# Factors of four tiles ahead of the rest, first loads on one queue, and another order for the last tile's second choice

## The chip, the cores and the metric

One core of one Trainium2 chip runs the kernel as a single launch. The metric is the device time of a run in microseconds (us), taken as the median of several runs. Five engines work from instruction streams of their own and wait for each other by semaphores: PE (TensorE, matmuls and transposes; PEld is its weight load), DVE (VectorE), ACT (ScalarE), POOL (GpSimd) and SP (SyncE, which here only starts transfers). ACT and POOL start transfers too.

## The reference, cut to what matters

```python
# x: 1354 x 256, adj: 1354 x 1354; 8 experts, hidden 512, two experts for a row
h = layernorm(x)
q, k, v = h @ Wq.T + bq, h @ Wk.T + bk, h @ Wv.T + bv
x = x + softmax(q @ k.T / 16 + 2 * adj) @ v
h = layernorm(x)
probs = softmax(h @ router_w + router_b)
gates = zeros(1354, 8), with each row's two largest probs kept
t = h @ w1[e] + b1[e]
y[e] = (silu(t @ wg[e] + bg[e]) * (t @ wv[e] + bv[e])) @ w2[e] + b2[e]
x = x + sum over e of gates[:, e] * y[e]
```

## The kernel before, in words

**Tiles.** The 1354 rows stand in 11 tiles of 128 (TILES); the last one, tile 10, has 74 rows (LAST). PER is 4, the number of tiles in a bank of PSUM, and GROUPS are tiles 0 to 3, 4 to 7 and 8 to 10. Float32 operands are split into a high part (made by ACT, as a copy to a shorter type) and a rest (made by DVE or POOL, by a subtraction), and each product takes three matmuls (`product`, L1007).

**Start.** SP loads x in the three groups, with the last tile's 74 rows on their own (L428 to L434), then b1 and, after a wait for Wq and Wk (L437), the first expert's weights. ACT loads Wv, the two biases bk and bq, Wk and Wq (L792 to L796). DVE makes the layer norm's statistics (`statistics`, L1399), group by group, then the factors: `rough_factors` (L1410) is a first guess of the inverse root and `finish_factors` (L362) refines it in three rounds of four small steps and two steps more, each waiting for the one before. FACTORS says for which tiles at once: 0 to 7 on DVE, 8 to 10 on POOL. With the factors ACT scales tiles 0 and 1 (FIRST) and POOL the others (`x_rows`, L631 and L798). PE turns Wv (L1020), turns the two biases as rows (L1025), multiplies Wq by Wk (L1031), so that no k is needed, and turns the scaled tiles (`transpose_x`, L1047). `turn_biases` (L1036) gives the bias terms by twelve matmuls of one column. Then a loop over the tiles makes v (`value_rows`, L1085); written by hand between its tiles are the turn of the first expert's w1 (L1064), the queries of a group (`queries`, L1096) and the first products of w1 with wg and wv. ACT's and DVE's streams have the same loop, with ACT's `matrix_hi` (splits a weight matrix, 128x2048), `keep_q` (queries from PSUM) and `q_part` (splits a tile of them) after tile 3.

**Attention.** `tiles(s)` (L1230 for PE) works on tile s: transposes of the probabilities of tile s - 1 in three parts (`turn_probs`), a bias sum (`sum_bias`, L1068: rows of b1 times wg or wv), half of an expert's product (`multiply`), the scores of tile s (`scores_of`, L1134), a turn of w1 into the bank COMB once ACT has copied the product out of it (`prod_done`), the mix with v and the other half of the product. DVE then adds adj and takes the maximum (`logits`), ACT the exponent. Scores of a tile need its query's rest from DVE (`q_rest`).

**Experts.** Each row goes to two experts; the lower expert number is its first choice, the higher its second. The rows of an expert fill blocks of 128; at most 29 blocks (BLOCKS), worked off in the order of the experts, so the second choices of the highest experts come last. ACT stores each block's output to `ys` (L995, semaphore `y_out`).

**End.** POOL gathers, for each tile and choice, the rows of `ys` by an indirect transfer (L731), in a fixed order: first choices of tiles 0 to 10, then second choices of tiles 0 to 10. Ahead of each it waits until `y_out` has reached a count, `needs[k, t]`, that DVE has worked out: for choice k, the blocks of all experts below expert 6 + k and those that the rows of expert 6 + k in tiles 0 to t fill (`until`, `beyond`; L1720 on). POOL multiplies by the gate and adds the first choices and those of two second choices (BY_POOL, `add_choice`); DVE adds the nine others after its last block (`add_second`, L1782). SP stores the result in four parts as the additions end, ACT the last tile's 74 rows.

## Time and profile before

| what | us |
| --- | --- |
| median of 3 runs | 407.39 (407.34 to 408.42) |
| the profiled execution, its own time | 409.27 |
| its span in the profile | 407.5 |
| PE busy | 382.1 (94%) |
| DVE busy | 301.9 (74%) |
| POOL busy | 271.6 (67%) |
| ACT busy | 177.5 (44%) |
| mean granted clock of PE, as a share of 2.4 GHz | 0.984 |

The profile's times start with the span. A row of the timeline has the start, the time to the end of the last instruction it merges, the engine, the line, the operation, output and inputs and the count; in brackets stands how long the engine was idle before it and whose signal ended that. Starts of transfers are rows of their own (SPq, ACTq). A busy PE is not PE at its peak, as matmuls are pipelined.

### The profile page before, as it was taken

Reading aid. Unit: us, or ns where it says so; the run is one execution under the profiler, and the core shown is the slowest. Engines: PE = TensorE matmul, PEld = TensorE weight load, DVE = VectorE, ACT = ScalarE, POOL = GpSimd, SP = SyncE. Lnnn points to the kernel's source line nnn. Section 1 sums busy time; section 2 is a strip of 40 time slices with the busy share of each in tenths; the row PEclk is TensorE's granted clock in tenths of the full one; section 3 lists DMA queues with packets and bytes.
Section 4 is the critical chain, followed back from the end, with each engine's and each line's share of the span. In section 5 each row is a group of like instructions: output and inputs, shape, how many; then the busy total and the mean of one; then the engine's idle time right before and its main releaser. Section 6 shows DMA issues by size and latency. Waiting matters only on the chain.

```text
span 407.5 us, 7941 instructions
## 1 busy us (share of the span) xinstructions
PE 382.1 (94%) x2273; PEld 330.8 (81%) x2273; DVE 301.9 (74%) x730; ACT 177.5 (44%) x312; POOL 271.6 (67%) x308
## 2 busy tenths in 40 slices
PE   1999989989999999999999999999999999999990
PEld 0788879868898998988988877788888888888890
DVE  4777867978596896886988688777758576667663
ACT  1375494526535545455265446553222223333320
POOL 4643867993665966858659771699997750677770
PEclk9999999989999999999999999999999999999996
DMA  6880659758598697697685996887874722322255
GB/s 215 271 295 35 208 161 385 251 184 274 170 325 242 206 325 239 234 303 229 244 273 176 388 368 217 285 273 264 264 285 136 282 93 67 93 90 66 65 157 163
DMA packets 54006, 89.65 MB, mean 220 GB/s; under 512 B 4130, under 2 KB 34274, under 8 KB 52940
## 3 DMA queue, kind: packets, MB, share of 16 engines
q1 hardware_dynamic: 43432, 75.64, 55.7%
q10 hardware_dynamic: 8420, 7.72, 6.0%
q0 software_dynamic: 2112, 5.77, 4.7%
q8 instruction: 21, 0.34, 0.3%
q14 instruction: 21, 0.17, 0.1%
HBM read 56.24 MB, written 32.88 MB: 219 GB/s over the span
## 4 chain that ended last, share of the span: by engine, by line
PE 81%; DVE 9%; issue 4%; POOL 2%; DMA 1%; ACT 1%; ACTq 0%; DVEq 0%; POOLq 0%
PE ps L1320 30%; PE ps L1010 29%; PE ps L1214 6%; PE ps L1363 3%; PE ps L1216 3%; PE ps L1162 3%; DVE acc L1444 2%; PE ps L1295 2%; PE ps L1064 1%; DMA bias_rows<-in_L_gnn_bq 1%; PE ps L1172 1%; DVE probs L1601 1%; PE ps L1070 1%; PE ps L1071 1%; POOL expert_rows L627 1%
## 5 line engine op out<-in xcount | busy, mean ns | idle before, releaser
L603 POOL TENSOR_TENSOR lo<-raw,hi 128x512 fp32r<-128x512 f32 x60 | 78.3, 1336 | 54.9 <-DVE acc L1444 50.4
L1320 PE MATMUL ps<-weights,bT_hi 128*128 (+1 forms) x232 | 72.5, 393 | 0.0
L1010 PE MATMUL ps<-hi,w1T_lo 128*128 128x512 f32 x128 | 52.9, 413 | 1.1 <-DVE w1T_lo L1385 1.0
L1010 PE MATMUL ps<-hi,w1T_hi 128*128 128x512 f32 x128 | 50.9, 398 | 0.0
L1010 PE MATMUL ps<-lo,w1T_hi 128*128 128x512 f32 x128 | 50.6, 395 | 0.0
L1320 PE MATMUL ps<-weights,bT_lo 128*128 (+1 forms) x116 | 48.5, 418 | 1.5 <-issue 1.5
L1320 PEld LDWEIGHTS ps<-weights,bT_hi 128*128 128x128 f32 x232 | 43.7, 189 | 7.5
L1214 PE MATMUL ps<-v,pT_hi 128*128 128x256 f32 (+3 forms) x242 | 44.9, 287 | 0.7 <-DVE pT_lo L1385 0.7
L1444 DVE SCALAR_TENSOR_TENSOR acc<-raw,b1T,acc 128x512 f32<-128x512 f32 x48 | 42.0, 874 | 1.5
L1320 PE MATMUL ps<-weights,gT_hi 128*128 (+1 forms) x232 | 42.6, 281 | 0.0
L742 ACT ACTIVATE bT_hi<-ps 128x256 fp32r<-128x256 f32 x29 | 11.1, 383 | 69.7 <-PE ps L1295 43.9
L731 POOL DMA_INDIRECT picked<-expert_out,ypos_i x22 | 21.5, 975 | 25.0 <-DMA expert_out<-ysum 21.8
L742 ACT ACTIVATE ring<-ps 128x512 f32<-128x512 f32 x28 | 16.7, 596 | 48.2 <-PE ps L1010 44.8
L1214 PEld LDWEIGHTS ps<-v,pT_hi 128*128 128x128 f32 (+3 forms) x242 | 36.9, 187 | 0.9 <-DVE pT_lo L1385 0.9
L1803 DVE TENSOR_TENSOR ps<-ps,bias 128x512 f32<-128x512 f32 x29 | 20.3, 700 | 22.2 <-PE ps L1320 19.2
L1320 PEld LDWEIGHTS ps<-weights,gT_hi 128*128 128x128 f32 x232 | 35.7, 189 | 0.0
L1320 PE MATMUL ps<-weights,gT_lo 128*128 (+1 forms) x116 | 35.0, 302 | 0.1
L1216 PE MATMUL ps<-v,pT_lo 128*128 128x256 f32 (+3 forms) x121 | 34.2, 283 | 0.0
L1385 DVE TENSOR_TENSOR pT_lo<-ps,pT_hi 128x512 fp32r<-128x512 f32 (+5 forms) x44 | 20.3, 502 | 16.8 <-ACT pT_hi L742 16.8
L688 POOL TENSOR_TENSOR weights<-landed,weights 128x2048 fp32r<-128x2048 f32 x7 | 32.3, 4615 | 0.4
L742 ACT ACTIVATE hi<-raw 128x2048 fp32r<-128x2048 f32 x16 | 30.4, 1899 | 0.0
L1010 PEld LDWEIGHTS ps<-hi,w1T_lo 128*128 128x128 f32 x128 | 24.5, 191 | 6.0 <-DVE w1T_lo L1385 1.3
(227 smaller groups left out, 961.5 us busy)
## 6 DMA issues: line engine op xcount, KB each, us to landing
expert_rows<-zeros SPq DMA_DIRECT2D x11, 1024.0 KB, 10.5
raw<-in_L_ffn_wg SPq DMA_DIRECT2D x8, 1024.0 KB, 6.7
raw<-in_L_ffn_wv SPq DMA_DIRECT2D x8, 1024.0 KB, 7.3
products<-ring SPq DMA_DIRECT2D x28, 256.0 KB, 6.3
landed<-products SPq DMA_DIRECT2D x7, 1024.0 KB, 8.0
adj_sb<-in_adj SPq DMA_DIRECT2D x10, 677.0 KB
bias<-biases SPq DMA_DIRECT2D x8, 640.0 KB, 5.7
w1raw<-in_L_ffn_w SPq DMA_DIRECT2D x8, 512.0 KB, 5.5
```

Source lines behind the costliest of these rows:

```text
L603: G.tensor_tensor(lo[j % RAWS][:, k, :], raw[j % RAWS][:, k, :], r32(hi[j % HIS][:, k, :]), ALU.subtract).then_inc(m_lo, 1)
L688: G.tensor_tensor(weights[:, e % SLOTS, AT_LO:AT_LO + C_SIZE], landed[:, e % SLOTS, AT_LO:AT_LO + C_SIZE], r32(weights[:, e % SLOTS, AT_HI ...
L731: pool.indirect_dma_start(out=picked[:, t, k, :], out_offset=None, in_=ys, in_offset=bass.IndirectOffsetOnAxis(ap=ypos_i[:, t, k:k + 1], a ...
L742: return nc.scalar.activation(o, i, ACT.Copy)
L1010: last = nc.tensor.matmul(o, a, b, start=begins and n == 0, stop=ends and n == len(m) - 1)
L1162: last = nc.tensor.transpose(ps[:w, 3 + c % 2, (k - k0) * P:(k - k0) * P + n], probs[:n, k * P:k * P + w], ident[:n, :n])
L1214: nc.tensor.matmul(ps[:n, MIX, 0:D], pT[0][:w, k, :n], v[:w, k, i, :], start=k == 0 and i == 1, stop=False)
L1216: last = nc.tensor.matmul(ps[:n, MIX, 0:D], pT[1][:w, k, :n], v[:w, k, 0, :], start=False, stop=k == TILES - 1)
L1320: last = nc.tensor.matmul(o, stationary[i][:, k, :], part(e, ats[j] + k * width, width), start=n == 0, stop=n == len(m) - 1)
L1385: return V.tensor_tensor(o, a, b, ALU.subtract)
L1444: V.scalar_tensor_tensor(acc[j % ACCS][:, :], buf[:, k, :], b1T[:, e * KH + k:e * KH + k + 1], first_row[:, :] if k == 0 else acc[j % ACCS ...
L1803: V.tensor_tensor(ps[:, BANK_G[s % 2], :], ps[:, BANK_G[s % 2], :], bias_part(e_gu, 0), ALU.add).then_inc(g_sum, 1)
```

## The change

- x is loaded in four parts (LOADS: tiles 0 and 1, 2 and 3, 4 to 7, 8 to 10). Wv, Wk and Wq move from ACT's queue to SP's, behind the first two parts; SP's wait for Wq and Wk goes.
- FACTORS become tiles 0 to 3 (DVE, nine steps, and a tenth for ACT's tile) and tiles 4 to 10 (POOL, 12 steps). The last two statistics and the second rough guess move behind the value rows of tile 0 on DVE. POOL scales tiles 0, 2 and 3, ACT tile 1, POOL then tiles 4 to 10.
- The biases' transpose goes ahead of Wv's on PE; the copies of it go from DVE to ACT, the small product `bqk_each` from DVE to POOL; `bk_turned` goes. The split of Wq by Wk moves behind tile 0 (ACT) and tile 1 (DVE), and PE's wait for it ahead of both turns of w1. The transposes of tiles 4 and 5 move between the two halves of the first queries.
- In `tiles(1)` the scores come ahead of the bias sum.
- POOL's order of second choices is 10, 0, 1, ... 9; POOL adds those of tiles 10 and 0, DVE those of 1 to 9. SP stores tile 10 first, as 64 (EVEN) and 10 rows, then the others in four parts; ACT stores none.

```diff
-    FIRST = 2
-
-    FACTORS = [(0, 2 * PER), (2 * PER, TILES - 2 * PER)]
+    LOADS = [(0, PER // 2), (PER // 2, PER - PER // 2)] + GROUPS[1:]
+    FACTORS = [(0, PER), (PER, TILES - PER)]
...
+            def load_x(i):
+                t0, n = LOADS[i]
                 whole = n if t0 + n < TILES else n - 1
                 sp.dma_start(x1[:, t0:t0 + whole, :],
                              x[t0 * P:(t0 + whole) * P, :].rearrange("(t p) d -> p t d", p=P)
-                             ).then_inc(x_in[g], 16)
+                             ).then_inc(x_in[i], 16)
+
+            load_x(0)
+            load_x(1)
+            sp.dma_start(wv_raw[:, :, :], Wv.rearrange("(k p) d -> p k d", p=P)).then_inc(wv_in, 16)
+            sp.dma_start(wk_raw[:, :, 0:D], Wk.rearrange("(k p) d -> p k d", p=P)).then_inc(wqk_in, 16)
+            sp.dma_start(wq_raw[:, :, :], Wq.rearrange("(k p) d -> p k d", p=P)).then_inc(wqk_in, 16)
+            load_x(2)
+            load_x(3)
             sp.dma_start(x1[:LAST, TILES - 1, :], x[(TILES - 1) * P:N, :]).then_inc(x_in[-1], 16)
             sp.dma_start(b1rows[:, :], b1.rearrange("e (k p) -> (e k) p", p=P)).then_inc(b1_in, 16)
...
-        def finish_factors(wait_ge, engine, g, queue):
-
-            mean, _, var, y, tmp, shift = factors_of(g)
-            count = 14 * g
-
-            def step(ins):
-                nonlocal count
-                count += 1
-                ins.then_inc(newton1, 1)
-                wait_ge(newton1, count)
-            wait_ge(rough1, 2 * g + 2)
-            for _ in range(3):
-                step(engine.tensor_tensor(tmp, y, y, ALU.mult))
-                step(engine.tensor_tensor(tmp, tmp, var, ALU.mult))
-                step(engine.tensor_scalar(tmp, tmp, -0.5, 1.5, ALU.mult, ALU.add))
-                step(engine.tensor_tensor(y, tmp, y, ALU.mult))
-            step(engine.tensor_tensor(tmp, mean, y, ALU.mult))
-            step(engine.tensor_scalar(shift, tmp, -1.0, None, ALU.mult))
-            queue.sem_inc(factors_done)
+        ROWS_SCALED = 9
+
+        def rows_ready(wait_ge, t):
+            if t == 1:
+                wait_ge(xn_done, 1)
+            else:
+                wait_ge(xn_last_done, max(t, 1))
...
-            sp.wait_ge(wqk_in, 32)
...
+            sp.wait_ge(pool_added, 1)
+            for a, b in ((0, EVEN), (EVEN, LAST)):
+                sp.dma_start(out[(TILES - 1) * P + a:(TILES - 1) * P + b, :], x1[a:b, TILES - 1, :]
+                             ).then_inc(result_out, 16)
             sp.wait_ge(pool_added, BY_POOL)
-            store_result(sp, 0, BY_POOL)
-            sp.wait_ge(added, PER)
-            store_result(sp, BY_POOL, BY_POOL + PER)
-            sp.wait_ge(added, TILES - 2 - BY_POOL)
-            store_result(sp, BY_POOL + PER, TILES - 2)
-            sp.wait_ge(added, TILES - 1 - BY_POOL)
-            store_result(sp, TILES - 2, TILES - 1)
-            sp.wait_ge(result_out, 16 * 5)
+            store_result(sp, 0, BY_POOL - 1)
+            for t0, t1 in ((BY_POOL - 1, PER), (PER, 2 * PER), (2 * PER, TILES - 1)):
+                sp.wait_ge(added, t1 - BY_POOL + 1)
+                store_result(sp, t0, t1)
+            sp.wait_ge(result_out, 16 * 6)
             sp.wait_ge(y_out, 16 * BLOCKS)
...
+            def group_rows(g):
+                _, _, half, y, tmp, _ = factors_of(g)
+                count = ROWS_SCALED + 1
+
+                def step(ins):
+                    nonlocal count
+                    count += 1
+                    ins.then_inc(newton1, 1)
+                    pool.wait_ge(newton1, count)
+                pool.wait_ge(rough1, 2 * g + 2)
+                for _ in range(3):
+                    step(G.tensor_tensor(tmp, y, half, ALU.mult))
+                    step(G.tensor_tensor(tmp, tmp, y, ALU.mult))
+                    step(G.tensor_scalar(tmp, tmp, 1.5, None, ALU.add))
+                    step(G.tensor_tensor(y, tmp, y, ALU.mult))
+                t0, n = FACTORS[g]
+                for t in range(t0, t0 + n):
+                    x_rows(t)
 
             pool.wait_ge(consts, 15)
-            pool.wait_ge(factors_done, 1)
-            for t in range(FIRST, 2 * PER):
+            pool.wait_ge(cleared, 7)
+            G.tensor_tensor(bqk_each[:, :], bqk[:, 0, :], wk_raw[:, :, D], ALU.mult).then_inc(bqk_mult, 1)
+            pool.wait_ge(newton1, ROWS_SCALED)
+            for t in (0, *range(2, PER)):
                 x_rows(t)
-            finish_factors(pool.wait_ge, G, 1, pool)
-            pool.wait_ge(factors_done, 2)
-            for t in range(2 * PER, TILES):
-                x_rows(t)
+            group_rows(1)
             pool.wait_ge(m_hi, 1)
...
-            order = [(k, t) for k in range(TOPK) for t in range(TILES)]
-            summed = [(0, t) for t in range(TILES)] + [(1, t) for t in range(BY_POOL)]
+            seconds = [TILES - 1, *range(TILES - 1)]
+            order = [(0, t) for t in range(TILES)] + [(1, t) for t in seconds]
+            summed = order[:TILES + BY_POOL]
...
-            act.dma_start(wv_raw[:, :, :], Wv.rearrange("(k p) d -> p k d", p=P)).then_inc(wv_in, 16)
             act.dma_start(bias_rows[0:KD, :], bk.rearrange("(k p) -> k p", p=P)).then_inc(bq_in, 16)
             act.dma_start(bias_rows[KD:2 * KD, :], bq.rearrange("(k p) -> k p", p=P)).then_inc(bq_in, 16)
-            act.dma_start(wk_raw[:, :, 0:D], Wk.rearrange("(k p) d -> p k d", p=P)).then_inc(wqk_in, 16)
-            act.dma_start(wq_raw[:, :, :], Wq.rearrange("(k p) d -> p k d", p=P)).then_inc(wqk_in, 16)
...
+            act.wait_ge(small_mm, 1)
+            copy(wk_raw[:, :, D], ps[:, 7, 128:128 + KD]).then_inc(cleared, 1)
+            copy(bqk[:, 0, :], ps[:, 7, 128 + KD:128 + 2 * KD]).then_inc(cleared, 1)
             act.wait_ge(wvT_mm, 1)
             copy(wvT[0][:, :, 0:D], by_k(ps[:, 5, :], KD)).then_inc(wvT_hi, 1)
             load_first_row(0)
-            for t in range(FIRST):
-                x_rows(t)
-            act.wait_ge(small_done, 1)
-            copy(wvT[0][:, :, D:VW], bk_turned[:, :, :]).then_inc(wvT_hi, 1)
-            act.wait_ge(wqk_mm, 1)
-            copy(wqk[0][:, :, :], ps[:, 4:7:2, 0:D]).then_inc(wqk_hi, 1)
+            x_rows(1)
             x_hi(0)
             x_hi(1)
             for t in range(TILES):
-                if t + 2 < TILES:
+                if t + 2 < PER or PER <= t < TILES - 2:
                     x_hi(t + 2)
                 v_part(t)
+                if t == 0:
+                    act.wait_ge(wvT_lo, 3)
+                    copy(wqk[0][:, :, :], ps[:, 4:7:2, 0:D]).then_inc(wqk_hi, 1)
+                if t == PER - 1:
+                    x_hi(PER)
+                    x_hi(PER + 1)
                 if t == 2:
                     w1_hi(0, 0, 5)
                     w1_hi(0, 1, 4)
                     down_hi(2)
             for s in range(BLOCKS + 3):
                 experts(s)
...
-            act.wait_ge(added, TILES - BY_POOL)
-            act.dma_start(out[span(TILES - 1, LAST), :], x1[:LAST, TILES - 1, :]).then_inc(result_out, 16)
...
+            TURNED_ROWS = 128
+            pe.wait_ge(bq_in, 32)
+            nc.tensor.transpose(ps[:, 7, TURNED_ROWS:TURNED_ROWS + 2 * KD], bias_rows[:, :], ident[:2 * KD, :2 * KD]
+                                ).then_inc(small_mm, 1)
             pe.wait_ge(wv_in, 16)
             for k in range(KD):
                 for m in range(KD):
                     last = nc.tensor.transpose(ps[:, 5, k * D + m * P:k * D + (m + 1) * P],
                                                wv_raw[:, m, k * P:(k + 1) * P], ident[:, :])
             last.then_inc(wvT_mm, 1)
-            TURNED_ROWS = 128
-            pe.wait_ge(bq_in, 32)
-            nc.tensor.transpose(ps[:, 7, TURNED_ROWS:TURNED_ROWS + 2 * KD], bias_rows[:, :], ident[:2 * KD, :2 * KD]
...
                 if t == 2:
+                    pe.wait_ge(wqk_lo, 1)
                     turn_w1(0, 0, 5)
-                    pe.wait_ge(wqk_lo, 1)
                     turn_w1(0, 1, 4)
                 if t == 3:
-                    queries(0)
+                    queries(0, range(1))
+                    transpose_x(PER)
+                    transpose_x(PER + 1)
+                    queries(0, range(1, KD))
...
                 if s == 1:
+                    scores_of(s)
                     pe.wait_ge(bias_row_done, 2)
                 sum_bias(j, MIX)
                 if 0 <= s - 3:
                 pe.wait_ge(prod_done, 2 * j)
                 multiply(j, 0)
                 turn_probs(s - 1, 2)
-                if s < TILES:
+                if 1 < s < TILES:
                     scores_of(s)
...
+            def finish_first():
+                mean, _, half, y, tmp, shift = factors_of(0)
+                dve.wait_ge(rough1, 2)
+                for i in range(3):
+                    V.tensor_tensor(tmp, y, half, ALU.mult).then_inc(newton1, 1)
+                    dve.wait_ge(newton1, 3 * i + 1)
+                    V.tensor_tensor(tmp, tmp, y, ALU.mult).then_inc(newton1, 1)
+                    dve.wait_ge(newton1, 3 * i + 2)
+                    V.scalar_tensor_tensor(y, tmp, 1.5, y, ALU.add, ALU.mult).then_inc(newton1, 1)
+                    dve.wait_ge(newton1, 3 * i + 3)
+                V.scalar_tensor_tensor(shift, y, -1.0, mean, ALU.mult, ALU.mult).then_inc(newton1, 1)
...
             statistics(0)
-            dve.wait_ge(small_mm, 1)
-            V.tensor_copy(wk_raw[:, :, D], ps[:, 7, 128:128 + KD]).then_inc(cleared, 1)
-            V.tensor_copy(bqk[:, 0, :], ps[:, 7, 128 + KD:128 + 2 * KD]).then_inc(cleared, 1)
             statistics(1)
             rough_factors(0)
-            finish_factors(dve.wait_ge, V, 0, dve)
+            finish_first()
             dve.wait_ge(wvT_hi, 1)
             sub(wvT[1][:, :, 0:D], ps[:, 5, :].rearrange("p (k n) -> p k n", k=KD), r32(wvT[0][:, :, 0:D])
                 ).then_inc(wvT_lo, 1)
             statistics(2)
-            rough_factors(1)
             dve.wait_ge(wqk_mm, 1)
-            V.tensor_copy(bk_turned[:, :, :], ps[:, 4:7:2, D:VW]).then_inc(small_done, 1)
-            V.tensor_tensor(bqk_each[:, :], bqk[:, 0, :], wk_raw[:, :, D], ALU.mult).then_inc(bqk_mult, 1)
-            dve.wait_ge(wvT_hi, 2)
-            dve.wait_ge(small_done, 1)
-            sub(wvT[1][:, :, D:VW], bk_turned[:, :, :], r32(wvT[0][:, :, D:VW])).then_inc(wvT_lo, 1)
+            V.tensor_copy(wvT[0][:, :, D:VW], ps[:, 4:7:2, D:VW]).then_inc(wvT_lo, 1)
+            dve.wait_ge(wvT_lo, 2)
+            sub(wvT[1][:, :, D:VW], ps[:, 4:7:2, D:VW], r32(wvT[0][:, :, D:VW])).then_inc(wvT_lo, 1)
             x_rest(0)
             x_rest(1)
             dve.wait_ge(small_mm, 2)
             V.tensor_copy(bqk_sum[:, :], ps[:, 7, 66:67]).then_inc(small_done, 1)
             V.tensor_scalar(bq_turned[:, :], ps[:, 7, 64:64 + KD], SCALE / 2, None, ALU.mult).then_inc(small_done, 1)
...
                 v_rows(t)
+                if t == 0:
+                    statistics(3)
+                    rough_factors(1)
+                if t == 1:
+                    dve.wait_ge(wqk_hi, 1)
+                    sub(wqk[1][:, :, :], ps[:, 4:7:2, 0:D], r32(wqk[0][:, :, :])).then_inc(wqk_lo, 1)
+                if t == PER - 1:
+                    x_rest(PER)
+                    x_rest(PER + 1)
...
-            for t in range(BY_POOL, TILES):
+            for t in range(BY_POOL - 1, TILES - 1):
```

## Rows read from the trace of the kernel before

**Rows 1.** The page's chain that ended last: share of the span by engine.

```profile
PE 81%; DVE 9%; issue 4%; POOL 2%; DMA 1%; ACT 1%; ACTq 0%; DVEq 0%; POOLq 0%
```

**Rows 2.** Timeline of the first 22 us (start, us; engine, line, operation).

```profile
8.75 0.36 DVE L1407 BATCH_NORM_AGGREGATE mv<-stats 128x2 f32<-128x6 f32 x4
...
10.38 3.81 PE L1031 MATMUL ps<-wk_raw,wq_raw 128*128 128x258 f32 x8 [3.19 <-DMA wq_raw<-in_L_gnn_Wq]
...
12.21 0.17 DVE L379 TENSOR_SCALAR rs<-rs 128x8 f32<-128x8 f32 x1
...
13.14 1.06 DVE L1403 BATCH_NORM_STATS2 stats<-x 128x6 f32<-128x256 f32 x3
...
15.55 0.61 PE L1039 MATMUL ps<-bqk_each,ones_f 128*128 128x1 f32 x4 [0.51 <-DVE bqk_each L1473]
...
15.84 0.19 POOL L374 TENSOR_TENSOR rs<-rs 128x3 f32<-128x3 f32 x1
...
17.01 0.41 PE L1055 MATMUL ps<-ident,xn_all 128*128 128x128 f32 x2
...
19.90 1.63 POOL L633 TENSOR_SCALAR xn_all<-x,rs 128x256 f32<-128x256 f32 x3 [0.21 <-POOLq L380]
```

**Rows 3.** Timeline around the first queries, 24 to 29 us.

```profile
24.06 1.91 ACT L742 ACTIVATE hi<-raw 128x2048 fp32r<-128x2048 f32 x1
...
25.87 1.40 ACT L820 ACTIVATE qT<-ps,bq_turned 128x512 f32<-128x512 f32 x2
...
27.62 0.37 ACT L742 ACTIVATE xT_hi<-ps 128x256 fp32r<-128x256 f32 x1
...
28.59 0.41 PE L1055 MATMUL ps<-ident,xn_all 128*128 128x128 f32 x2 [0.17 <-DVE xT_lo L1385]
```

**Rows 4.** Timeline at 55 to 57 us.

```profile
55.71 1.39 DVE L1385 TENSOR_TENSOR qs_lo<-qT,qs_hi 128x256 fp32r<-128x256 f32 x1
...
56.96 0.47 PE L1070 MATMUL ps<-acc_lo,ones_r 128*128 128x512 f32 x1 [0.99 <-POOL acc_lo L608]
```

**Rows 5.** Timeline of the last gathers (POOL) and expert stores (ACTq).

```profile
378.13 0.33 ACTq L995 DMA_DIRECT2D expert_out<-ysum  x1
...
380.62 0.98 POOL L731 DMA_INDIRECT picked<-expert_out,ypos_i  x1 [1.28 <-DMA expert_out<-ysum]
...
392.46 0.33 ACTq L995 DMA_DIRECT2D expert_out<-ysum  x1
...
397.23 0.96 POOL L731 DMA_INDIRECT picked<-expert_out,ypos_i  x1 [0.30 <-issue]
```

**Rows 6.** Timeline of the last additions and the last store.

```profile
397.98 3.64 DVE L1786 SCALAR_TENSOR_TENSOR x<-picked,gates,x 128x256 f32<-128x256 f32 x9
...
401.65 0.50 ACTq L1003 DMA_DIRECT2D out<-x  x1
```

**Rows 7.** Stretch at the end: length, busy (count) by engine, PEclk, DMA share, GB/s.

```profile
405.50:406.00 0.50, 0.00 (x0) 0.00 (x0) 0.00 (x0) 0.00 (x0) 0.00 (x0) 0.50 0.14 49
```

**Rows 8.** Stretches of the first 20 us, columns as in Rows 7.

```profile
2.00:4.00 2.00, 0.00 (x0) 0.00 (x0) 0.00 (x0) 0.59 (x1) 1.94 (x10) 1.00 0.77 267
...
4.00:6.00 2.00, 0.86 (x4) 0.71 (x4) 0.68 (x3) 0.69 (x1) 0.97 (x5) 1.00 1.07 371
...
6.00:8.00 2.00, 0.49 (x3) 0.18 (x1) 1.70 (x11) 0.60 (x1) 0.00 (x0) 1.00 1.09 348
...
11.00:12.00 1.00, 1.00 (x4) 0.81 (x3) 0.84 (x5) 0.00 (x0) 0.00 (x0) 1.00 0.51 49
...
19.00:20.00 1.00, 1.00 (x8) 1.00 (x6) 0.58 (x2) 0.21 (x2) 0.62 (x4) 0.50 1.04 407
```

**Rows 9.** Chain that ended last, in order of time: the scores of tile 1.

```profile
61.08 3.73 PE ps L1010 x18
```

**Rows 10.** Transfers from 393 to 408 us: count, KB each, median us to landing.

```profile
expert_out<-ysum ACTq DMA_DIRECT2D x3, 128.0 KB, 1.8
...
picked<-expert_out,ypos_i POOLq DMA_INDIRECT x5, 2.9
```

More of the change, by code:

```diff
@@ L59, in attention_then_top2_experts @@
     KD, KH = D // P, H // P
+    EVEN = LAST - LAST % 16
     REGION = TILES * P + P
@@ L181, in attention_then_top2_experts @@
         bq_turned = keep.place("bq_turned", [P, KD])
-        bk_turned = keep.place("bk_turned", [P, KD, 2])
         bqk_sum = keep.place("bqk_sum", [P, 1])
@@ L287, in attention_then_top2_experts @@
         ys = nc.dram_tensor("expert_out", [BLOCKS * P, D], F32, kind="Internal").ap()
-        x_in = [sem(f"x_in{g}") for g in range(len(GROUPS))]
+        x_in = [sem(f"x_in{i}") for i in range(len(LOADS))]
         wv_in, wqk_in, bq_in = sem("wv_in"), sem("wqk_in"), sem("bq_in")
@@ L427, in store_product @@
                     sp.dma_start(products[e, :, c:c + H], ring[:, i % 2, :]).then_inc(prod_out[i % 2], 16)
-            for g, (t0, n) in enumerate(GROUPS):
+            def load_x(i):
+                t0, n = LOADS[i]
                 whole = n if t0 + n < TILES else n - 1
@@ L1048, in transpose_x @@
                 w = width(t)
-                if t < FIRST:
-                    pe.wait_ge(xn_done, t + 1)
-                else:
-                    pe.wait_ge(xn_last_done, t - FIRST + 1)
+                rows_ready(pe.wait_ge, t)
+                if t >= 2:
                     pe.wait_ge(xT_lo, t - 1)
@@ L1088, in value_rows @@
                 if t == 0:
-                    pe.wait_ge(wvT_lo, 2)
+                    pe.wait_ge(wvT_lo, 3)
                 if t >= 2:
@@ L1094, in value_rows, with queries @@
                          for k in range(KD)]).then_inc(v_mm, 1)
-            def queries(g):
+            def queries(g, parts=range(KD)):
                 t0, n = GROUPS[g]
                 cols = slice(t0 * P, min(N, (t0 + n) * P))
-                for m in range(KD):
+                for m in parts:
                     if g > 0:
@@ L1112, in _ @@
             for t in range(TILES):
-                if t + 2 < TILES:
+                if t + 2 < PER or PER <= t < TILES - 2:
                     transpose_x(t + 2)
@@ L1387, in _ @@
             MAGIC = float(0x5f3759df)
+            HALF_MAGIC = float(0x5f3759df - (1 << 30) - (1 << 22))
             def rough_rsqrt(y, var):
@@ L1397, in _, with statistics, rough_factors @@
             V.memset(wk_raw[:, :, D + 1], 0.0).then_inc(cleared, 1)
-            def statistics(g):
-                t0, n = GROUPS[g]
-                dve.wait_ge(x_in[g], 16 if t0 + n < TILES else 32)
+            def statistics(i):
+                t0, n = LOADS[i]
+                dve.wait_ge(x_in[i], 16 if t0 + n < TILES else 32)
                 for t in range(t0, t0 + n):
                     V.bn_stats(stats[:width(t), t, :], x1[:width(t), t, :]).then_inc(stat_done, 1)
+            def rough_factors(g):
+                t0, n = FACTORS[g]
                 dve.wait_ge(mv_done, t0 + 1)
@@ L1408, in statistics @@
                 dve.wait_ge(mv_done, t0 + n + 1)
-            def rough_factors(g):
                 _, var, half, y, _, _ = factors_of(g)
-                V.tensor_scalar(half, var, EPS, None, ALU.add).then_inc(rough1, 1)
+                V.tensor_scalar(half, var, EPS, -0.5, ALU.add, ALU.mult).then_inc(rough1, 1)
                 dve.wait_ge(rough1, 2 * g + 1)
-                rough_rsqrt(y, half).then_inc(rough1, 1)
+                V.tensor_scalar(y.bitcast(I32), half.bitcast(I32), -0.5, HALF_MAGIC, ALU.mult, ALU.add
+                                ).then_inc(rough1, 1)
+            def finish_first():
[9 more added lines that the diff above has]
+                V.scalar_tensor_tensor(shift, y, -1.0, mean, ALU.mult, ALU.mult).then_inc(newton1, 1)
             def v_rows(t):
@@ L1495, in _ @@
                     w1_rest(0, 1, 4)
-                    dve.wait_ge(small_done, 4)
+                    dve.wait_ge(small_done, 3)
                 if t == 3:
```

26 lines of the change are left out of this document (10 added, 16 removed).

## The prediction, made before the changed kernel ran

> **What bounds the kernel now.** I read the chain of waits first: TensorE holds 81% of it [rows 1], so a change has to shorten TensorE's own work, fill a stretch in which it idles, or shorten what follows its last matmul. Then I looked for the places where the four parts of the change touch such a stretch.
>
> *The start.* TensorE waits for Wq until 10.38 us [rows 2]. DVE meanwhile aggregates the statistics of tiles 4 to 7 and then walks a chain of two rough and 14 dependent steps, 0.2 us apart, whose last starts at 12.21 [rows 2]. Dense work (third transpose, value rows) starts at 17.01 [rows 2]. From there it is not TensorE alone that sets the pace: ScalarE splits a weight matrix (1.91 us), moves the first queries (1.40) and only then, at 27.62, copies tile 6's transposes; TensorE turns tile 8 at 28.59, after a short wait [rows 3].
>
> *After the first softmax.* TensorE stands 0.99 us before the bias sum at 56.96 [rows 4].
>
> *The end.* The 22 gathers run on GpSimd in the order written by hand. Each waits until enough expert blocks are stored. The first second-choice gather (tile 0) starts at 380.62, 2.49 us after the store that began at 378.13; the last one (tile 10) at 397.23 [rows 5]. VectorE's nine additions then run from 397.98 to 401.62, and ScalarE issues the last store at 401.65 [rows 6]. That store of 74 rows crawls at 49 GB/s, at 0.14 of the DMA engines [rows 7]; the span ends at 407.5.
>
> **The change part by part.** The sum is made against the profiled execution: span 407.5 us, its own time 409.27, so 1.77 lie around the span. The median of the runs shown is 407.39, 1.88 below it; I carry differences over to the median.
>
> *Loads on one queue.* Wv, Wk and Wq leave ScalarE's queue and stand on SyncE's behind two loads of x, ahead of the rest of x; the two small bias loads become ScalarE's first. SyncE no longer waits for Wq before the first weights, so those are issued some 5 us earlier, still behind the first loads. Wq is the fifth load of 262 kB, 1.31 MB in all. The stretches from 2 to 8 us moved 267, 371 and 348 GB/s [rows 8]: 0.53 MB by 4, 1.28 by 6, so 1.31 by 6.1; with 0.5 until the semaphore, 6.6. Bounds: 6.1 (no lag) and 10.38 (no gain); 6.6, since the rate of [rows 8] leaves no room for more. Gain up to TensorE's product of Wq and Wk: 3.8.
>
> *Product to dense work.* Eight matmuls, 3.81; four transposes, 0.9; twelve bias matmuls from 15.55 to 17.01, 1.46 [rows 2]. The product of the biases moves from VectorE to GpSimd, idle then, and the two small copies to ScalarE, idle too; the half microsecond between the transposes and 15.55 goes. Dense work starts at 12.8, 4.2 early. The factors of the first four tiles (ten steps of 0.2 in place of 16 for eight tiles) end near 8 and are covered by the product, as are their rows: three on GpSimd at 0.54 each [rows 2] and one on ScalarE.
>
> *What is late next.* The factors of tiles 4 to 10 now wait. VectorE takes up the last statistics behind the value rows of tile 0, near 14.95 (12.8, transposes 0.4, matmuls 0.75, ScalarE 0.4, VectorE 0.6). Three statistics take 1.06, seven aggregates at 0.09 (0.36 for four) 0.65, two rough steps 0.4 [rows 2]: 17.05. GpSimd then makes 12 steps; its 14 of before filled 15.84 to 19.70, 0.28 each, so 3.3: 20.4, and the rows of tiles 4 and 5 come at 20.95 and 21.5 [rows 2]. On VectorE, queued behind those statistics, are the rest of tile 3's transposes (0.4), tile 1's values (0.6) and the rest of Wq·Wk (0.7): 18.8. TensorE has value rows 0 to 2 done at 15.9 and waits 2.9 us for that rest, since the wait now stands ahead of both turns of w1. From 18.8 it turns w1 (1.05), makes value row 3 (0.75), half the queries (1.4) and tiles 4 and 5's transposes (0.8, with latency): 22.8. ScalarE copies them by 23.3, splits the matrix (1.91), moves the queries (1.40), splits a query tile (0.35): it reaches tile 6 at 27.0, against 27.62 [rows 3]. Of 4.2 early, 0.6 remains. Bounds: a gain of 4.2, if nothing of this binds, and a loss of 0.5 (the clock, next). I take -0.6.
>
> *The clock.* In before, the granted clock reads 0.50 (1.2 GHz) from about 19 to 22 us [rows 8], after a stretch of one-column matmuls and short waits, and 1.00 at 11, although TensorE had stood for 3.2 us until 10.38 [rows 2]. A new wait of 2.9 us ending at 18.8 could put w1, value row 3 and the queries at 1.2 GHz: at most half of the 3 us, 1.5, of which 1.1 falls ahead of ScalarE's chain: a loss of 0.5 in place of -0.6. The Trainium skill (TensorE: Matmul & The Clock Gate, Part 1) says that the clock is granted by recent activity and falls to 1.2 GHz after idling; by that the start would lose 0.5, without it gain 0.6. The trace agrees at 19 us, not at 11. Since before pays for such a stretch too, the sum has none for after; the loss is a rival.
>
> *Scores ahead of the bias sum.* The scores of tile 1 need the query remainder, which ends at 57.10 [rows 4], so TensorE waits until 57.13 in place of 56.96; one short stop between sum and product (0.3) goes. But the scores (18 matmuls, 3.73 [rows 9]) now delay the bias sum: it ends at 61.4, the product (12 matmuls at 0.235) at 64.2, the last transposes of the probabilities at 64.5. ScalarE, in order, copies the bias row behind that sum (to 62.2), splits a matrix (1.91, to 64.1), then copies the product that w1's turn waits for: 64.4 to 65.0. The turn, and the first mix behind it, wait 0.5 for that: 0.2 - 0.3 + 0.5, some 0.3 to 0.4 later. I take +0.3; bounds -0.2 (ScalarE in time) and +1 (twice its copy).
>
> *The gather moved first: the wait that is added.* The reference's inputs, run through its router, give the experts 303, 174, 168, 331, 203, 197, 906 and 426 rows: 3, 2, 2, 3, 2, 2, 8 and 4 blocks, 26 of 29. The count that a second choice of tile t waits for is cumulative: 22 blocks of experts 0 to 6, plus those that expert 7's rows of tiles 0 to t fill. Tile 0 needs 23, tile 10 all 26. The trace bears out 23: the store at 378.13 is the 23rd. The 26th is issued at 392.46 [rows 5]. So the moved gather starts at 392.46 + 2.49 = 394.95, not at 380.62. Queued behind it on GpSimd: the addition for tile 10's first choice, ten gathers, two additions. Behind those gathers wait VectorE's nine additions and SyncE's stores. The run from first to last second-choice gather took 397.23 - 380.62 = 16.61 [rows 5] and has the same pieces (two gathers with additions by GpSimd, then bare gathers): the last, tile 9's, starts at 411.56. Landing: 2.9 median [rows 10]; at most 3.9 for the last of before (addition nine begins at 401.14 [rows 6]); I take 3.2: 414.8. Addition 0.48, issue and landing of two tiles: 1.8 for 128 kB [rows 10] plus 0.4 for as much again at 348 GB/s: 417.5; 0.3 to close the span: 417.8.
>
> *Split store.* Tile 10's 64 and 10 rows leave SyncE near 400.3, ahead of its wait for tile 0, and ScalarE's last issue goes. Between 49 [rows 7] and 348 GB/s [rows 8] they take 1.5 or 0.2 us and are hidden by 14 us of gathers: nothing. Uncovered, the saving is the 3.4 of the last rival.
>
> **Sum.** Tail 417.8 - 407.5 = +10.3; start -0.6; scores +0.3; GpSimd's last gather meets the 512 kB store of tiles 4 to 7, 0 to 0.8, say +0.4. In all +10.4: span 417.9, median 407.39 + 10.4 = 417.8.
>
> **Rivals.**
> 1. *The start keeps its 4.2 us.* If the rest of Wq·Wk or GpSimd's factors come early enough, ScalarE's chain begins 3.6 earlier. For: loads and product do gain that. Against: the order on VectorE and ScalarE, by which ScalarE reaches tile 6 only 0.6 earlier [rows 3]. 417.8 - 3.6 = 414.2. Chance 0.10.
> 2. *Half clock after the new wait*, as above, and again after the shifted stall at 57: +1.1 and up to 1.5: 418.9 to 420.4. For: the new wait is longer than those ahead of 19 us. Against: no fall after 10.38, after a longer one. Chance 0.12.
> 3. *The other side: the moved gather hardly waits.* Place: the count read ahead of it. If it needed 23 blocks as tile 0 does, gathers would end as now at 397.23, additions at 401.62, and the last store would be two full tiles (2.2 plus 0.3 from 401.65: 404.1) in place of the slow 74 rows: -3.4, with -0.3 from the rest 403.7. It decides at 24: a block more is 4.86 us (378.13 to 392.46 is three periods, the last a little shorter), which turns -3.4 into +1.5. For: before, tile 10 is gathered last and its wait never shows. Against: the cumulative sum. Chance 0.04, and 0.02 for 24 blocks (408.5).
>
> **How the numbers follow.** Forecast as summed: 0.72. With rivals 1 and 2 that makes 0.94 for slower. About 0.3% (1.2 us) is what a measurement of this kernel can tell from no change; only the 24-block case lies inside it: same 0.02. Faster 0.04. The range reaches to rival 1's 414.2 and into rival 2, with the unknowns of landing (2.9 to 3.9) and of the scores: 414.0 to 420.5.
>
> **What would show it.** In the changed profile: GpSimd idle some 15 us ahead of its twelfth gather, ended by the store of expert output; its last gather near 411.5; no TensorE work after 398; last store 256 kB. At the start: Wq·Wk at 6.6, a wait of TensorE for Wq·Wk's rest of 2 to 3 us, GpSimd's steps from about 17, tile 8's transpose near 28. Near 57 a wait for the query remainder, then one for ScalarE's copy of a product. Wrong it is if the twelfth gather starts before 385, or if tile 8 is transposed before 26.

## The result, and the profile after

The changed kernel takes 423.25 us (median of 4 runs, 422.4 to 424.08) against 407.37 for the kernel before in the same session: a ratio of 1.0393, 95% interval 1.0353 to 1.0433. It is slower, as forecast, but by 15.9 us where I forecast 10.4, and 423.25 lies outside my range, 414.0 to 420.5. The profiled execution took 424.08 with a span of 422.3, 14.8 above the 407.5 of before.

Three landmarks of the two traces divide these 14.8 us. From the store that holds the 26th block to the end of the span: 407.5 - 392.46 = 15.04 before, 422.3 - 397.05 = 25.25 after, so the tail cost 10.2. The first matmul of the first tile's mix (probabilities by values) stands at 65.00 before and at 71.85 after: 6.85 were lost by then, 6.42 of them already at tile 10's transposes (36.88 and 43.30). Between 72 and 397 us 2.3 came back.

TensorE's share of the chain fell from 81% [rows 1] to the one shown first here. What grew are the shares of DMA (1% before) and ACT (1% before); DVE's did not (9% before), so these shares do not point at what is found below. From the page of the changed kernel:

```profile
PE 75%; DVE 8%; issue 5%; DMA 4%; ACT 3%; POOL 2%; POOLq 1%; SPq 1%; ACTq 0%; DVEq 0%
```

The timeline of the changed kernel, in the places that answer to [rows 2 to 6]: start, duration, engine, line, operation, and in brackets the idle time before it with what ended it.

```profile
8.05 3.81 PE L1042 MATMUL ps<-wk_raw,wq_raw 128*128 128x258 f32 x8 [0.68 <-DMA wq_raw<-in_L_gnn_Wq]
13.83 0.41 PE L1064 MATMUL ps<-ident,xn_all 128*128 128x128 f32 x2
...
19.27 1.83 PE L1073 MATMUL ps<-ident,w1raw 128*128 128x128 f32 x8 [2.19 <-DVE wqk_lo L1398]
21.53 9.00 POOL L626 TENSOR_SCALAR xn_all<-x,mv,rs 128x256 f32<-128x256 f32 x7
...
28.29 0.37 ACT L754 ACTIVATE xT_hi<-ps 128x256 fp32r<-128x256 f32 x1
29.25 0.41 PE L1064 MATMUL ps<-ident,xn_all 128*128 128x128 f32 x2 [1.46 <-DVE xT_lo L1398]
29.48 4.04 DVE L1472 SCALAR_TENSOR_TENSOR acc<-raw,b1T,acc 128x512 f32<-128x512 f32 x1
30.50 2.47 POOL L596 TENSOR_TENSOR lo<-raw,hi 128x512 fp32r<-128x512 f32 x2
33.60 1.27 POOL L596 TENSOR_TENSOR lo<-raw,hi 128x512 fp32r<-128x512 f32 x1 [0.63 <-DVE acc L1472]
34.01 0.66 PE L1064 MATMUL ps<-ident,xn_all 128*128 128x128 f32 x2 [3.32 <-DVE xT_lo L1398]
...
43.30 0.29 PE L1064 MATMUL ps<-ident,xn_all 74*128 74x74 f32 x2
...
63.59 0.50 PE L1021 MATMUL ps<-xT_hi,qs_lo 128*128 128x512 f32 x1 [1.18 <-DVE qs_lo L1398]
71.44 0.66 PE L1073 MATMUL ps<-ident,w1raw 128*128 128x128 f32 x4 [0.36 <-ACT ring L754]
71.85 0.48 PE L1226 MATMUL ps<-v,pT_hi 128*128 128x256 f32 x2
...
397.05 0.33 ACTq L1008 DMA_DIRECT2D expert_out<-ysum  x1
399.53 0.99 POOL L743 DMA_INDIRECT picked<-expert_out,ypos_i  x1 [15.89 <-DMA expert_out<-ysum]
416.25 0.96 POOL L743 DMA_INDIRECT picked<-expert_out,ypos_i  x1 [0.30 <-issue]
```

Two things are to be seen in the start that the prediction has no line for. GpSimd's seven rows take 9.00 us, 1.29 each, where a row took 0.54 before [rows 2]. And a step of VectorE's bias sum (line 1472), 0.74 us long where nothing disturbs it, takes 4.04: it begins 1.02 us ahead of GpSimd's first subtraction, under the last of its rows, and ends at 33.52, 0.55 us behind GpSimd's two subtractions. Queued behind it on VectorE is the rest of tile 7's transposes, for which TensorE stands 3.32 us before it turns tile 9 at 34.01 (30.05 before).

The stretches of the changed kernel (length, busy time and count of PE, PEld, DVE, ACT and POOL, then PEclk, DMA share, GB/s):

```profile
2.00:4.00 2.00, 0.24 (x1) 0.18 (x1) 0.45 (x2) 1.08 (x3) 1.94 (x10) 1.00 0.94 297
4.00:6.00 2.00, 0.00 (x0) 0.00 (x0) 1.86 (x11) 0.13 (x2) 1.17 (x7) 1.00 1.02 300
6.00:8.00 2.00, 1.11 (x4) 0.71 (x4) 1.42 (x9) 0.59 (x2) 0.40 (x1) 1.00 0.99 283
20.00:22.00 2.00, 2.00 (x12) 2.00 (x11) 0.92 (x2) 1.19 (x2) 1.52 (x6) 0.50 0.00 1
30.00:33.00 3.00, 0.68 (x6) 0.47 (x4) 3.00 (x1) 0.47 (x2) 2.97 (x3) 1.00 0.02 5
35.00:39.00 4.00, 4.00 (x14) 3.32 (x13) 3.15 (x9) 3.23 (x5) 2.98 (x2) 0.50 0.00 0
85.00:90.00 5.00, 5.00 (x39) 4.80 (x37) 4.89 (x4) 0.42 (x1) 4.76 (x3) 1.00 1.05 378
90.00:95.00 5.00, 3.34 (x21) 2.63 (x20) 4.89 (x11) 2.63 (x4) 4.54 (x4) 1.00 0.35 113
```

From 30 to 33 us DVE shows 3.00 us busy with one instruction: a "busy" engine that is waiting. TensorE works 0.68 us there, and then runs at 0.50 of its clock (1.2 GHz) from 35 to 39, where before read 1.00. So tile 8 is 0.66 late (29.25 for 28.59), tile 9, behind the 3.32 of standing, 3.96, and tile 10, behind the half clock, 6.42. Of the 2.3 us that came back, 1.6 lie between the second and the third tile's mix: 19.79 us before, 18.15 after. TensorE stops there in both (busy 3.34 of 5.00 from 90 to 95 here, 3.98 of 5.00 from 85 to 90 before), but the clock read 0.70 from 85 to 90 in the profiled run of before, and stayed at 1.00 here.

### The profile page after: what moved, and what is told of

Read it like the earlier page. It is cut to its first block, busy times and chain, and to the rows that moved or that the text cites. A ratio compares the mean times of both kernels' runs of the same rounds, so it can differ in the third digit from the quotient of the medians.

```text
span 422.3 us, 7932 instructions
## 1 busy us (share of the span) xinstructions
PE 382.9 (91%) x2273; PEld 331.9 (79%) x2273; DVE 305.3 (72%) x723; ACT 177.1 (42%) x312; POOL 279.9 (66%) x308
## 3 DMA queue, kind: packets, MB, share of 16 engines
q10 hardware_dynamic: 7528, 6.85, 5.0%
## 4 chain that ended last, share of the span: by engine, by line
PE 75%; DVE 8%; issue 5%; DMA 4%; ACT 3%; POOL 2%; POOLq 1%; SPq 1%; ACTq 0%; DVEq 0%
PE ps L1333 28%; PE ps L1021 25%; PE ps L1226 6%; DVE acc L1472 3%; PE ps L1228 3%; PE ps L1376 3%; PE ps L1174 2%; PE ps L1073 2%; PE ps L1308 2%; DMA products<-ring 1%; DMA wq_raw<-in_L_gnn_Wq 1%; POOLq L722 1%; PE ps L1042 1%; PE ps L1184 1%; DVE probs L1630 1%
## 5 line engine op out<-in xcount | busy, mean ns | idle before, releaser
L1472 DVE SCALAR_TENSOR_TENSOR acc<-raw,b1T,acc 128x512 f32<-128x512 f32 x48 | 45.3, 943 | 1.5
L620 POOL DMA_INDIRECT expert_rows<-xn_all,posi_all x22 | 24.0, 1089 | 7.4 <-issue 5.0
## 6 DMA issues: line engine op xcount, KB each, us to landing
expert_rows<-zeros SPq DMA_DIRECT2D x11, 1024.0 KB, 10.2
```

What stands on the lines that cost most here:

```text
L620: pool.indirect_dma_start(out=xs, out_offset=bass.IndirectOffsetOnAxis(ap=posi_all[:, t, k:k + 1], axis=0), in_=xn2_all[:, t, :], in_offse ...
L1472: V.scalar_tensor_tensor(acc[j % ACCS][:, :], buf[:, k, :], b1T[:, e * KH + k:e * KH + k + 1], first_row[:, :] if k == 0 else acc[j % ACCS ...
```

## The experiments

Theory T: the moved gather costs the tail 10.2. Theory A: the new form of the row scaling costs the start. Theory B: the new order of the start costs it, whatever the form. Theory C came with the first traces: the loss is VectorE's step held behind GpSimd's work. Each kernel was timed against the kernel before on its own chip, so ratios are compared; the changed kernel has 1.0393.

**The form alone undone (e1).**

```diff
-                G.tensor_scalar(..., mv[:w, t, 0:1], rs[:w, 1, t:t + 1], ALU.subtract, ALU.mult)
+                G.tensor_scalar(..., rs[:w, 1, t:t + 1], rs[:w, 3, t:t + 1], ALU.mult, ALU.add)
...
+                step(G.tensor_tensor(tmp, mean, y, ALU.mult))
+                step(G.tensor_scalar(shift, tmp, -1.0, None, ALU.mult))
```

> The changed kernel with GpSimd's row scaling written again as a product and a sum with two factors of one table (two more steps for the shift), everything else as changed. Theory A (the form of the scaling is what makes seven rows take 9.00 us instead of about 3.8): the rows of tiles 4 to 10 end near 26 instead of 30.50, tile 9 is transposed near 30.5 instead of 34.01, and the time falls by about 4 to 418.0-420.0 us. Theory B (the late factors and the order of the start cost it, whatever the form): rows may be faster, but the time stays at 422.5-424.

419.33 us against 407.81: 1.0265 (1.0194 to 1.0337). The timeline of this run:

```profile
24.42 4.66 POOL L626 TENSOR_SCALAR xn_all<-x,rs 128x256 f32<-128x256 f32 x7
29.05 2.49 POOL L596 TENSOR_TENSOR lo<-raw,hi 128x512 fp32r<-128x512 f32 x2
...
30.95 1.14 DVE L1474 SCALAR_TENSOR_TENSOR acc<-raw,b1T,acc 128x512 f32<-128x512 f32 x1
...
32.57 0.41 PE L1066 MATMUL ps<-ident,xn_all 128*128 128x128 f32 x2 [0.43 <-DVE xT_lo L1400]
39.40 0.29 PE L1066 MATMUL ps<-ident,xn_all 74*128 74x74 f32 x2
```

Theory A's time holds, its reason does not: in this run dense work began 1.4 us later (15.22), the rows 2.9 us later than in the changed kernel and ended only 1.5 earlier (29.05 for 30.50), and tile 10 still came 3.9 us earlier. What is gone is the held step (1.14 us) and the half clock behind it.

**The tail undone, and the tail alone (e2, e3).** The one edit is the other's reverse; the stores of the result that go with it are not shown:

```diff
-            order = [(k, t) for k in range(TOPK) for t in range(TILES)]
+            seconds = [TILES - 1, *range(TILES - 1)]
+            order = [(0, t) for t in range(TILES)] + [(1, t) for t in seconds]
...
-            for t in range(BY_POOL, TILES):
+            for t in range(BY_POOL - 1, TILES - 1):
```

> The changed kernel with the gathers in their order of before (the last tile's second choice last), the additions and the stores of before with it; the start and the scores as changed. Theory T (the moved gather costs the tail 10.2 us because it waits for the last block): 423.25 - 10.2 = 413.0, within 412-414 us. Rival (the tail is long because the start is late, and the place of the gather matters little): above 418 us.

> The kernel before with only the new order of the gathers, additions and stores of the last part. Theory T: 407.4 + 10.2 = 417.6, within 416.5-418.5 us, first second-choice gather about 2.5 us after the last but two store of a block. Rival (as in the run with the order of before): below 412 us.

e2: 413.8 against 407.81, 1.0149 (1.0078 to 1.0219). e3: 417.73, 1.0235 (1.0177 to 1.0292). So the tail is worth 9.5 us when taken off and 9.9 when put on: theory T, and it adds to the start without touching it. From the timeline of e3:

```profile
391.64 0.33 ACTq L998 DMA_DIRECT2D expert_out<-ysum  x1
...
394.12 0.97 POOL L734 DMA_INDIRECT picked<-expert_out,ypos_i  x1 [16.45 <-DMA expert_out<-ysum]
...
410.79 0.95 POOL L734 DMA_INDIRECT picked<-expert_out,ypos_i  x1 [0.30 <-issue]
```

GpSimd stands 16.45 us and goes on 2.48 us behind the 26th store, and the last gather is 16.67 behind the first second-choice one: the prediction's 2.49 and 16.61, with a start that nothing has changed.

**The form alone done (e4).** The first pair of lines of e1, the other way round, in the kernel before.

> The kernel before with only GpSimd's row scaling written as a difference and a product (mean of one table, factor of another); start, scores and tail as before. Theory A: each of the nine rows takes 1.2-1.3 us instead of 0.54, GpSimd's last row ends some 6 us later, and the time rises by 1 to 6 us. Rival (the 1.25 us of the changed kernel came from what else ran at that time): rows stay at 0.5-0.6 us and the time at 407.4 within 0.3%.

410.23 against 407.81: 1.0047 (1.0009 to 1.0084), some 2 us, at the low end of theory A's 1 to 6. Its timeline:

```profile
27.62 0.41 PE L1055 MATMUL ps<-ident,xn_all 128*128 128x128 f32 x2
27.85 4.87 DVE L1444 SCALAR_TENSOR_TENSOR acc<-raw,b1T,acc 128x512 f32<-128x512 f32 x1
28.37 3.80 POOL L603 TENSOR_TENSOR lo<-raw,hi 128x512 fp32r<-128x512 f32 x3
...
34.96 0.29 PE L1055 MATMUL ps<-ident,xn_all 74*128 74x74 f32 x2
```

The rows take 1.22 each, as theory A says, and end 6.9 us later than before (28.4 for 21.5), yet most of that is hidden: without the late factors, TensorE has each row when it wants it. The step of VectorE is held here too, for 4.87 us and behind three subtractions, but it meets them one step later in the order, when TensorE has already turned tile 9; tile 10 follows after 7.34 us instead of 6.83. A slow row is cheap, a held step costs what is queued behind it.

**The held step taken away (e5).** One wait more, on GpSimd, in the changed kernel:

```diff
             for k in range(KH):
-                pool.wait_ge(acc_done, k + 1)
+                pool.wait_ge(acc_done, max(k + 1, 3))
                 chunk_lo(0, k)
```

> The changed kernel with one wait more on GpSimd: its first subtraction of the first expert matrix starts only when VectorE has made the third step of that matrix's bias sum, so that GpSimd stands still behind its last rows (still 9.00 us for seven) while VectorE makes that step. Theory C (the loss of the start is VectorE's step held for 4.04 us behind GpSimd's unbroken run, the slow rows only bring the two together): the step takes 0.7-1.3 us, tile 9 is transposed near 31 instead of 34.01, the half clock after it goes, and the time is 418-420.5 us. Theory A in its plain form (rows that are slow by themselves keep TensorE waiting): tile 9 stays near 34 and the time at 422.5-424.

418.76 against 408.05: 1.0257 (1.021 to 1.0303), 4.5 us below the changed kernel by the medians and 5.5 by the ratios. Its timeline:

```profile
28.13 1.02 DVE L1472 SCALAR_TENSOR_TENSOR acc<-raw,b1T,acc 128x512 f32<-128x512 f32 x1
29.30 5.93 POOL L596 TENSOR_TENSOR lo<-raw,hi 128x512 fp32r<-128x512 f32 x4
29.63 0.41 PE L1064 MATMUL ps<-ident,xn_all 128*128 128x128 f32 x2 [0.30 <-DVE xT_lo L1398]
29.86 1.25 DVE L1472 SCALAR_TENSOR_TENSOR acc<-raw,b1T,acc 128x512 f32<-128x512 f32 x1
36.46 0.29 PE L1064 MATMUL ps<-ident,xn_all 74*128 74x74 f32 x2
```

The rows are as slow as in the changed kernel (9.00 for seven) and the order is the changed one, but from tile 8's transposes to tile 10's it takes 8.56 us (27.90 to 36.46), against 14.05 in the changed kernel and 8.29 before. That speaks against theory B, and against A in its plain form: theory C.

GpSimd hardly stands for the wait: its rows end at 29.28, and the first subtraction starts at 29.30. That the step was not just luckier in its timing is shown by two other traces, e2 without the wait and e10 (below) with it. In both the step begins 1.14 us ahead of the end of the rows (31.96 and 32.22), and from tile 8 to tile 10 it takes 13.75 and 8.55 us. First e2, then e10:

```profile
30.82 4.13 DVE L1472 SCALAR_TENSOR_TENSOR acc<-raw,b1T,acc 128x512 f32<-128x512 f32 x1
31.93 2.48 POOL L595 TENSOR_TENSOR lo<-raw,hi 128x512 fp32r<-128x512 f32 x2
```

```profile
31.08 1.01 DVE L1473 SCALAR_TENSOR_TENSOR acc<-raw,b1T,acc 128x512 f32<-128x512 f32 x1
32.24 5.94 POOL L595 TENSOR_TENSOR lo<-raw,hi 128x512 fp32r<-128x512 f32 x4
```

How early e5's tile 10 (36.46, against 36.88 before) and first mix (64.99, against 65.00) come is in part luck of this execution. Its dense work began at 12.58, and the same start in e10 began it at 14.70, with tile 10 at 39.41 and the first mix at 67.58.

**One subtraction instead of two (e9).** The same wait, but for k = 1 on (`max(k + 1, 3 if k else 1)`).

> The changed kernel with GpSimd's wait for the third step of the bias sum put between its first and its second subtraction, so that only one subtraction (about 1.25 us) follows the rows without a gap. In the changed kernel that step began 1.02 us ahead of the end of the rows, met two subtractions and ended 0.55 us behind the second. If each subtraction holds VectorE by itself and the next one in line goes ahead of it: the step ends about 0.55 us behind the first one and takes near 2.8 us instead of 4.04. If the step is held by something else than the subtractions (the rows, the DMA): 4 us again, or below 1.3 as in the run with the wait ahead of both.

One run: 420.89 us. Its timeline:

```profile
28.79 2.89 DVE L1472 SCALAR_TENSOR_TENSOR acc<-raw,b1T,acc 128x512 f32<-128x512 f32 x1
29.87 1.26 POOL L596 TENSOR_TENSOR lo<-raw,hi 128x512 fp32r<-128x512 f32 x1
31.76 4.66 POOL L596 TENSOR_TENSOR lo<-raw,hi 128x512 fp32r<-128x512 f32 x3 [0.63 <-DVE acc L1472]
32.16 0.66 PE L1064 MATMUL ps<-ident,xn_all 128*128 128x128 f32 x2 [2.18 <-DVE xT_lo L1398]
```

The step ends at 31.68, again 0.55 us behind GpSimd's subtraction (31.13), and is 1.15 us shorter for one subtraction less. The subtractions hold it; TensorE's wait falls from 3.32 to 2.18 with it.

**What makes a row slow (e8).** The kernel before with a form of its own for each tile; tiles 2 to 7 run in this order:

> The kernel before with another form of the row scaling for each tile, so that part of the output is not the reference's: tile 2 product and sum of factors of one table (rs, rs); tile 3 difference and product of two tables (mv, rs); tile 4 difference and product of one table; tile 5 product and sum of two tables; tile 6 sum and product of one table; tile 7 product and difference of one table; tiles 8 to 10 as 2, 3 and 2. If the operation sets the duration: tiles 3 and 4 (and 9) at 1.2-1.3 us, tiles 2, 5, 8 and 10 at 0.54. If the two tables set it: tiles 3, 5 and 9 at 1.2-1.3, tiles 2, 4, 6 and 7 at 0.54. If the product coming first sets it: tiles 3, 4, 6 and 9 at 1.2-1.3, tile 7 at 0.54.

The timeline of GpSimd in that run:

```profile
12.49 0.56 POOL L633 TENSOR_SCALAR xn_all<-x,rs 128x256 f32<-128x256 f32 x1 [7.38 <-DVEq L380]
13.03 1.25 POOL L633 TENSOR_SCALAR xn_all<-x,mv,rs 128x256 f32<-128x256 f32 x1
14.27 1.25 POOL L633 TENSOR_SCALAR xn_all<-x,rs 128x256 f32<-128x256 f32 x1
15.49 0.56 POOL L633 TENSOR_SCALAR xn_all<-x,rs,mv 128x256 f32<-128x256 f32 x1
16.03 0.57 POOL L633 TENSOR_SCALAR xn_all<-x,rs 128x256 f32<-128x256 f32 x1
16.57 1.24 POOL L633 TENSOR_SCALAR xn_all<-x,rs 128x256 f32<-128x256 f32 x1
```

Difference then product is slow from one table (14.27) as from two (13.03); product then sum is fast from two tables (15.49) as from one (12.49). So it is the operations, not the tables. Nor is it which operation comes first: of the last two, tile 6, sum then product, is fast (16.03) and tile 7, product then difference, is slow (16.57). The three forms with a difference take 1.24 to 1.25 us, the three with a sum 0.56 to 0.57. By these rows a sum with a negated mean, then the product, would keep the fast form without two more steps for the shift; no run tries that in the changed kernel.

**The scores undone (e7).** The scores of the second tile again behind the product's first pass.

> The changed kernel with the second tile's scores again behind the first pass of the products, as before. By my term for this step (+0.3, seen as +0.4 in the trace of the changed kernel): 422.9, within 0.3% of 423.25, and mix(0) starts 15.4 us after the first logits instead of 15.8. If the new place is worth something else than the trace says: outside 422-424.

423.68 against 408.05, 1.0382 (1.0339 to 1.0425): the same time within what can be told. In the trace the first mix starts 15.45 us after the first logits (71.45 - 56.00), against 15.83 in the changed kernel (71.85 - 56.02) and 15.42 before (65.00 - 49.58). The new place costs 0.4, visible in the traces alone.

**The last store cut in two (e6).** In the kernel before:

```diff
-            act.dma_start(out[span(TILES - 1, LAST), :], x1[:LAST, TILES - 1, :])
+            for a, b in ((0, EVEN), (EVEN, LAST)):
+                act.dma_start(out[(TILES - 1) * P + a:(TILES - 1) * P + b, :], x1[a:b, TILES - 1, :])
```

> The kernel before with one edit: the last tile's 74 rows are stored by ScalarE as 64 and 10 rows instead of as 74. If the 74 rows in one transfer are what the end waits for (407.5 - 401.65 = 5.9 us after the issue, with .14 of the DMA engines busy at the end), the span ends 1.5-3 us earlier: 404.5-406 against 407.4-407.8. If the transfer ends no sooner for the cut, within 0.3% of the time before.

406.91 against 408.05: 0.9978 (0.9947 to 1.0009), an interval that still holds no change. In the profile the last store is issued at 401.71, as before (401.65), and the span ends at 405.3 instead of 407.5; nothing moves after 404.5, where the kernel before crawled on [rows 7]. In the changed kernel this part is hidden by the gathers and earns nothing.

**Put together (e10, e11).** The changed start with e5's wait, scores and gathers as before, the last store cut: e10 with the slow rows, e11 with the fast ones.

> The changed start with GpSimd's extra wait (its rows still difference and product), scores and gathers as before, the last tile stored as 64 and 10 rows by ScalarE. From the parts: start 0 to -0.4 with that wait, tail 0, split store -1 to -2.2: 0.5% below the kernel before, 405-407.5 us where that has 407.8. If the start costs more than the trace of the run with the extra wait shows: 408-410.

> As the run with the slow form, and GpSimd's rows as product and sum (with two more steps for the shift). Theory A plus C: with no held step left, faster rows help only where TensorE waits for tiles 4 and 5, which come 0.4 to 1.2 us earlier: 404.5-407 us, at most 1 us below the run with the slow form. If the form had a price beside the held step: 2 us or more below it.

e10: 406.54 against 407.66, 0.9957 (0.9923 to 0.9992), the one version below the kernel before by more than its interval. e11: 406.97, 0.9998 (0.9973 to 1.0024). With no held step the fast form earned nothing that could be seen. How much of e10's gain is the store and how much the start stays open, since e6 alone reached a ratio that overlaps it.

## Why the prediction was wrong, point by point

- **Loads on one queue** (forecast: Wq·Wk at 6.6, dense work at 12.8, 4.2 early). 8.05 and 13.83, 3.2 early. I used the rates of before, 267, 371 and 348 GB/s [rows 8]; one queue moved 297, 300 and 283 in the same stretches. By these 1.31 MB are in by 6.4 instead of 6.1, so most of the 1.45 us missed at Wq·Wk lies elsewhere, and stays open. In the other traces Wq·Wk starts at 7.49 to 8.34 with these loads and at 9.67 to 10.03 with those of before: a gain, mis-sized by a microsecond or two, and of little weight, as TensorE then waits anyway.
- **The new wait for the rest of Wq·Wk** (until 18.8, 2.9 long). Until 19.27, 2.19 long. Right in kind, half a microsecond late.
- **GpSimd's rows "0.54 each"** (tiles 4 and 5 at 20.95 and 21.5; ScalarE at tile 6 at 27.0). The duration came from [rows 2], from a row written as product and sum; the change writes a difference and a product, which takes 1.25 in e8, 1.22 in e4 and 1.29 in the changed kernel. Here the prediction took the price of one form for another. ScalarE came to tile 6 at 28.29, though not for the rows' sake: TensorE works without a gap from 19.27 to the transposes of tiles 4 and 5 at 23.90, most of it at half clock. In e5, which has no half clock there, TensorE did wait for these rows, 0.31 and 0.77 us.
- **The start, -0.6 us with bounds -4.2 to +0.5.** This is the step that failed: with the tail undone (e2), start and scores together cost 6.0 us, of which 0.4 are the scores'. At tile 10 it is +6.4 in the trace. I followed every wait on a semaphore behind the late rows, and asked of GpSimd only when its rows come. I did not ask what VectorE does while GpSimd, now late, runs rows and subtractions with no gap, and so put the held step at nothing; it is worth 4.5 to 5.5 us of the whole time (e5).
- **The rest of the start.** Without the held step the time of e5, 418.76, is near the forecast 417.8, but that does not bear out the gain of 0.6: e5's ratio, 1.0257, lies inside the interval of the tail alone (e3), so the rest of the new start is worth nothing that can be told. The traces scatter by more than 0.6: the first logits start at 49.17, 50.54 and 52.12 with the new start and no held step (e5, e11, e10), at 49.58, 49.73 and 50.85 with the start of before (before, e6, e3). In e10 TensorE's value-row matmuls from 15.38 on take 0.42 us each, as they do in the changed kernel where the clock reads 0.50, in e5 those from 12.96 on 0.28; the granted clock reads 1.00 in both stretches.
- **The sign was in the trace of before.** Its timeline has the same step beside one subtraction:

```profile
29.64 1.27 POOL L603 TENSOR_TENSOR lo<-raw,hi 128x512 fp32r<-128x512 f32 x1 [0.70 <-DVE acc L1444]
30.27 1.20 DVE L1444 SCALAR_TENSOR_TENSOR acc<-raw,b1T,acc 128x512 f32<-128x512 f32 x1
```

  1.20 instead of 0.74, and an end 0.56 us behind the subtraction's. Two durations of one instruction were the question to ask.
- **The clock** (no price in the sum; a rival with 1.1 to 1.5). It read 0.50 at 20 to 22 us, as that rival has it and as it did in before, and again from 35 to 39 behind the stand of 3.32 us, which no rival has. That second stretch is 2.46 of the 6.42: 9.29 us from tile 9 to tile 10, against 6.83 before and in e5. It went with the held step: the second fall is there in e2, e7 and e9, where TensorE stands for that step, and not in e1, e5, e10 and e11.
- **Scores ahead** (+0.3). +0.4, by the waits named: 1.18 for the query rest (before, 0.99 for the bias row's rest), 0.36 for ScalarE's copy. Right.
- **The moved gather** (+10.3: start 2.49 behind the 26th store, last gather 16.61 later). +10.2 in the trace: 2.48 and 16.72; 9.5 and 9.9 by the times of e2 and e3. Right in both terms; the count of blocks carried it. The 0.4 that I added for the collision with the big store is not found in that sum.
- **Rivals.** The kept 4.2 us did not come. The gather that hardly waits did not come: 15.89 us of standing.

## What to carry to other kernels

When a change makes an engine late, look not only at who waits for its results but at what the other engines do at the time it now works: another engine's instruction can be held by its work, with no semaphore between them, and shows as busy. Take a duration only from a row with the same operations, and follow up every instruction that has two durations in one trace. A step that is moved forward is worth nothing until what it waits for is counted; here a count of blocks gave the tail within a microsecond.
